# All score products in 64-column tiles of the PE array, and the first pair's maximum written into its rows by PE, ACT and DVE

## The chip, the cores and the metric

One Trainium2 chip runs the kernel as one program on its 8 cores. The metric is the device time of the slowest core in microseconds (us), the median of several runs. Engines are named as in the profile: PE is TensorE (PEld its weight loads), DVE is VectorE, ACT is ScalarE, POOL is GpSimd, SP is SyncE, which here only issues DMAs. A "q" behind an engine (SPq, ACTq) means that engine's DMA queue.

## The reference

```python
# x: (4, 1024, 128) f32; W_qkv: (16, 128, 24); W_out: (16, 8, 128)
def attn(x):                       # 16 heads of 8, causal
    q, k, v = split(einsum('bsd,ndh->bnsh', x, W_qkv), 3)
    a = softmax(q @ k.T * 8**-0.5 + mask)
    out = (a @ v).reshape(B, -1, S)
    return einsum('bds,nhd->bsd', out, W_out)
def ffn(x):                        # x_prev is x shifted by one row of S
    xr, xk = mu_r*x + (1-mu_r)*x_prev, mu_k*x + (1-mu_k)*x_prev
    return sigmoid(xr @ W_r.T) * (square(relu(xk @ W_k.T)) @ W_v.T)
x = x + attn(layernorm(x))
x = x + ffn(layernorm(x))
```

## The kernel before

Two cores share one batch row. Each has all 1024 keys (8 tiles of 128) and 512 queries of its own (8 groups of 64, `P = 64`, `Q = 512`). Heads are worked off in 8 pairs.

**The operands of the scores.** Each head has a block of `qa` (128 partitions x 512 queries) and of `ka` (128 x 1024 keys), both bf16. Rows 0 to 71 hold the products of three bf16 parts of q and k, rows 72 to 79 mask rows. From row 80 on (`MASK_ROWS`) `ka` is all ones and `qa` zero, but for three rows of `qa` that take the negated maximum of each query, in three bf16 parts: a product over all 128 rows then gives score minus maximum. Heads 0 and 1 are put together by PE (`place`, L874), heads 2 to 9 and 10 to 15 by two batches of 20 DMAs each on SP's queue (L360, L382; semaphores `qk_in`).

**First pass** (`first_pass(f)`, 72 chunks, 9 to a pair): the scores of 64 queries of the pair's two heads side by side on 128 partitions, two products a chunk or four (L896), each 64 columns wide (`128*64` in the profile: 128 rows of the array, 64 of its columns), e = 0 into partitions 0 to 63 and e = 1 into 64 to 127. In 5 of 9 chunks one product with all 128 columns (L903) adds the causal mask of the diagonal. A chunk goes into one of three banks (`bank1`), and DVE takes its maxima (L672). When the ninth chunk of a pair is read, DVE joins and splits the maxima (L681 to L698, `MAX_STAGES`).

**The maximum's way.** PE transposes the split maxima into the bank `shared` (`transpose_max`, L910), ACT copies them to `max_rows` (`copy_max`, L503), and two DMAs bring them into `qa` (`place_max`, L344): on ACT's queue for pairs 0 and 1, on SP's for the others. They count on `max_in[p % 2]`. SP's second batch waits for `max_in[0]`, that is for pair 0's maximum to have landed (L371).

**Second pass** (`second(n)`, 72 steps, 9 to a pair): the same scores the other way round, keys on partitions. One or two products (L1007), the weights 128 keys of `ka`, all 128 columns of the array, moving 512 queries of `qa` in all, into one of three banks (`bank2`). ACT takes the exponential (L568, semaphore `exp_done`), POOL masks the diagonal (L472), and sets of four chunks are multiplied with the values in 32-column tiles (L986) into `acc`. When a unit of four heads is full, ACT copies `acc` (L561), PE transposes it (L993), and DVE divides by the sums (L708, L718).

**Order.** PE's order is written out: `FILL` up to the first 16 chunks; then, for each two steps n and n+1: `second(n)`, `second(n+1)`, the first-pass chunks of both, `events(n)`, `events(n+1)` (transposes of a maximum or of outputs, the row before, and `values`). `FILL` also holds the scores of the query just before the core's own ("scores 0", "scores 1", L923 and L924, read by DVE in L730), which the second layer needs. The bank `acc` takes the projected values first (L859, evacuated by ACT, `v_ready`), later the row before, then the outputs. After step 53 no first-pass chunk is left; after step 71 the second layer follows as one chain.

Of the kernel before, what the change touches and what calls it, by code (L numbers as in the profile page):

```python
# [31 lines left out]
P = 64  # L32
# [6 lines left out]
PARTS = 3  # L39
PRODUCT_ROWS = PARTS * PARTS * H  # L40
MASK_ROWS = PRODUCT_ROWS + T
VW = 32
SCALE = H ** -0.5
EPS = 1e-5
# [62 lines left out]
for _u in range(UNITS):  # L107
    for _k in range(SETS):
# [3 lines left out]

FILL = ([("rows", b) for b in range(4)]
        + [("first", 0), ("first", 1), ("rows", 4), ("first", 2), ("first", 3), ("rows", 5)]
        + [("first", f) for f in range(4, CHUNKS)] + ["values", "before", "max"]
        + [("first", f) for f in range(CHUNKS, AHEAD)])

FP_AT = {}
# [27 lines left out]
def build(nc, x_keys, x_own, x_before, w_qkv, w_rest, mu, key_rows, query_rows, sel, before_rows, consts, out):  # L146
    ctx = ExitStack()
    with ctx:
# [117 lines left out]
        b_values_ready = sem("b_values_ready")  # L266
        b_rstd_ready = sem("b_rstd_ready")
        before_ready = sem("before_ready")
        s1_full = sem("s1_full")
        s1_read = sem("s1_read")  # L270
        max_ready = sem("max_ready")
# [61 lines left out]
        def wait_placed(eng, last):  # L333
# [2 lines left out]
                eng.wait_ge(sel_by_dve, sum(b <= last for b in by_dve))  # L336
            eng.wait_ge(sel_by_act, sum(b not in by_dve for b in range(last + 1)))

        def place_max(eng, p):

            eng.wait_ge(shared_read, reads(f"MAX{p}"))
            for e in range(2):
                dst = qa[MASK_ROWS:MASK_ROWS + PARTS, 2 * p + e, :].rearrange("a (j q) -> a j q", q=P)
                eng.dma_start(dst, max_rows[:, p % 2, P * e:P * e + P]).then_inc(max_in[p % 2], 16)  # L344

        @block.sync
        def _(sp):
# [20 lines left out]
            for r, (first, end) in enumerate(BATCHES):  # L368
                sp.wait_ge(cleared_by_pool, 2 * (r + 1))
                if r:  # L370
                    sp.wait_ge(max_in[0], 32)  # L371
                load_mask_rows(first, end, qk_in[r])
                for n, part_ready in enumerate((hi_ready, mid_ready, lo_ready)):
                    for side in range(2):
                        if r == 0 and n < 2:
                            sp.wait_ge(part_ready, 3 if side else 2)
                        elif r == 0:
                            sp.wait_ge(*((last_lo_ready, 1) if side else (lo_ready, 2)))
                        for m in range(PARTS):
                            at = PARTS * m + n if side else PARTS * n + m  # L380
                            src = (q_parts, k_parts)[side]
                            sp.dma_start((qa, ka)[side][at:PRODUCT_ROWS:PARTS * PARTS, first:end, :],  # L382
                                         src[H * first:H * end, n, :]).then_inc(qk_in[r], 16)
# [114 lines left out]
        def _(act):  # L498
# [4 lines left out]
                return s.activation(dst, src, ACT.Copy)  # L503

            def copy_max(p):
                if p >= 2:
                    act.wait_ge(max_in[p % 2], 32 * (p // 2))
                evacuate_shared(f"MAX{p}", max_rows[:, p % 2, :],
                                shared[0:PARTS * T, 0:64].bitcast(BF16)).then_inc(shared_read, 1)
                if p < MAX_BY_SYNC:  # L510
                    place_max(act, p)
# [31 lines left out]
            s.activation(w_sum[:, :], shared[:, 0:D], ACT.Copy).then_inc(shared_read, 1)  # L543
            copy_values(0)
            copy_values(1)
            copy_max(0)

            wait_before(act, "bias")
            for u in range(2):
# [49 lines left out]
        def _(dve):  # L599
# [156 lines left out]
            for f in range(AHEAD):  # L756
                first_pass_read(f)
                if f == CHUNKS - 1:
                    work_on_before("scores 0")
                    work_on_before("scores 1")  # L760
            for n in range(STEPS):
# [67 lines left out]
        def _(pe):  # L829
# [48 lines left out]
            def first_pass(f):  # L878
# [19 lines left out]
                if ends:  # L898

                    if f < CHUNKS:  # L900
                        pe.wait_ge(filled, 6)
                    places = bank[:, :].rearrange("p (a c) -> p a c", c=P)[:, ends[0] // P::7 - ends[0] // P or 1, :]
                    last = mm(places, ident_b[:, :], later_own[:, :].unsqueeze(1).broadcast_to([128, len(ends), P]),  # L903
                              start=False, stop=True)
                last.then_inc(s1_full, 1)

            def transpose_max(p):
                wait_shared(pe, f"MAX{p}")
                pe.wait_ge(max_split, p + 1)
                nc.tensor.transpose(shared[0:PARTS * T, 0:64].bitcast(BF16), max_parts[:, p % 2, :],  # L910
                                    ident_b[:, :]).then_inc(shared_full, 1)

            def do_before(what):

# [45 lines left out]
            for step in FILL:  # L960
                if step == "values":
                    project_values(1)
                elif step == "before":
                    do_before("scores 0").then_inc(b_full, 1)
                    do_before("scores 1").then_inc(b_full, 1)
                elif step == "max":
                    pe.wait_ge(filled, 2)
                    transpose_max(0)
                elif step[0] == "rows":
                    place(step[1])  # L970
                else:
# [25 lines left out]
            def second(n):  # L997

                if n % CHUNKS == 0:
                    p = n // CHUNKS  # L1000
                    pe.wait_ge(max_in[p % 2], 32 * (p // 2 + 1))
                if n >= RING:
                    pe.wait_ge(exp_done, n - RING + 1)
                elif n:
                    pe.wait_ge(b_exp, n)
                for h, i, q0, count, at in second_pass(n):
                    last = mm(bank2[n % RING][:, at:at + count], ka[:, h, 128 * i:128 * i + 128],  # L1007
                              qa[:, h, q0:q0 + count], start=True, stop=True)
                last.then_inc(s2_full, 1)

            def events(n):
# [144 lines left out]
```

## Time and profile before

| | us |
|---|---|
| median of 3 runs | 122.69 (122.65 to 122.71) |
| profiled execution, own time | 123.69 |
| its span (slowest core, core 6) | 121.6 |
| spans of the 8 cores | 118.7 to 121.6 |
| busy: PE / DVE / ACT / POOL | 109.8 / 82.2 / 57.5 / 48.5 |

The span goes from the first to the last instruction of a core; the execution's own time is 2.1 us above its longest span. Times in the profile are counted from the span's start. PE's busy time is modelled from pipelined products, so what a product costs is read from one start to the next and not from its duration.

### The profile page before, as it was taken

Reading aid. Unit: us, or ns where it says so; the run is one execution under the profiler, and the core shown is the slowest. Engines: PE = TensorE matmul, PEld = TensorE weight load, DVE = VectorE, ACT = ScalarE, POOL = GpSimd, SP = SyncE. Lnnn points to the kernel's source line nnn. Section 1 sums busy time; section 2 is a strip of 40 time slices with the busy share of each in tenths; the row PEclk is TensorE's granted clock in tenths of the full one; section 3 lists DMA queues with packets and bytes.
Section 4 is the critical chain, followed back from the end, with each engine's and each line's share of the span. In section 5 each row is a group of like instructions: output and inputs, shape, how many; then the busy total and the mean of one; then the engine's idle time right before and its main releaser. Section 6 shows DMA issues by size and latency. Waiting matters only on the chain.

```text
span 121.6 us, 2466 instructions; the slowest of 8 cores (118.7 to 121.6 us)
## 1 busy us (share of the span) xinstructions
PE 109.8 (90%) x888; PEld 58.7 (48%) x888; DVE 82.2 (68%) x228; ACT 57.5 (47%) x113; POOL 48.5 (40%) x110
## 2 busy tenths in 40 slices
PE   4998996994899999999999999999999889799880
PEld 4996631351225573334434434444354425399750
DVE  5882798895969839988569987479951202085552
ACT  4032532410433545643379743479657995411530
POOL 7599989950010212212123324136326353604000
PEclk9999999999756999999999999999999999999998
DMA  2990334433054332000000000000000000000002
GB/s 71 229 252 32 47 109 140 144 81 111 16 88 119 104 100 66 3 1 1 5 1 4 0 7 0 0 1 6 0 5 2 0 5 0 0 0 5 0 0 86
DMA packets 4651, 5.60 MB, mean 46 GB/s; under 512 B 1208, under 2 KB 2984, under 8 KB 4640
## 3 DMA queue, kind: packets, MB, share of 16 engines
q1 hardware_dynamic: 4532, 5.44, 16.8%
q8 instruction: 7, 0.11, 0.4%
q14 instruction: 4, 0.03, 0.1%
q10 hardware_dynamic: 108, 0.01, 0.1%
HBM read 2.04 MB, written 0.26 MB: 19 GB/s over the span
## 4 chain that ended last, share of the span: by engine, by line
PE 66%; DVE 10%; SPq 10%; ACT 4%; issue 3%; DMA 3%; POOL 1%; DVEq 0%; POOLq 0%; ACTq 0%
PE acc L986 15%; PE scores L896 14%; PE scores L1007 13%; SPq L382 10%; PE shared L834 7%; DVE part_max L672 5%; PE scores L903 4%; DMA ka<-k_parts 3%; PE shared L993 3%; ACT probs L568 2%; PE acc L941 2%; PE acc L934 1%; PE shared L910 1%; PE scores L849 1%; PE scores L1070 1%
## 5 line engine op out<-in xcount | busy, mean ns | idle before, releaser
L672 DVE TENSOR_REDUCE part_max<-scores 128x1 f32<-128x512 f32 (+1 forms) x72 | 46.5, 682 | 12.0 <-PE scores L903 9.0
L568 ACT ACTIVATE probs<-scores 128x512 f32<-128x512 f32 x72 | 38.9, 610 | 24.0 <-PE scores L1007 22.4
L472 POOL TENSOR_SCALAR_AFFINE_SELECT probs<-probs 128x128 f32<-128x128 f32 (+1 forms) x72 | 20.4, 283 | 54.3 <-ACT probs L568 54.2
L896 PE MATMUL scores<-ka,qa 128*64 128x512 bf16 (+3 forms) x192 | 27.9, 356 | 3.8 <-DMA ka<-k_parts 1.5
L1007 PE MATMUL scores<-qa,ka 128*128 128x64 bf16 (+7 forms) x128 | 23.5, 294 | 0.9 <-ACT probs L568 0.5
L986 PE MATMUL acc<-probs,va 128*32 128x512 f32 (+7 forms) x256 | 19.4, 412 | 0.0
L1007 PEld LDWEIGHTS scores<-qa,ka 128*128 128x128 bf16 x128 | 9.1, 99 | 13.5 <-ACT probs L568 7.4
L896 PEld LDWEIGHTS scores<-ka,qa 128*64 128x64 bf16 x192 | 8.2, 110 | 15.0 <-issue 7.0
L986 PEld LDWEIGHTS acc<-probs,va 128*32 128x32 f32 x256 | 6.6, 109 | 6.9 <-issue 4.7
L834 PE MATMUL shared<-ident 128*128 128x128 f32 x44 | 8.1, 372 | 1.6 <-POOL ident L399 1.6
L903 PE MATMUL scores<-later_own,ident_b 128*128 128x128 bf16 (+1 forms) x40 | 9.0, 225 | 0.0
L834 PEld LDWEIGHTS shared<-ident 128*128 128x128 f32 x44 | 7.9, 284 | 1.6 <-POOL ident L399 1.6
L903 PEld LDWEIGHTS scores<-later_own,ident_b 128*128 128x128 bf16 x40 | 3.9, 96 | 9.6 <-issue 9.6
L834 PE MATMUL scores<-ident 128*128 128x128 f32 x48 | 5.8, 277 | 0.0
L708 DVE RECIPROCAL inv<-shared 128x16 f32<-128x16 f32 x7 | 1.8, 253 | 5.9 <-PE shared L993 5.9
L407 POOL TENSOR_TENSOR rstd<-var_eps,minus_half 128x4 f32<-128x4 f32 x3 | 3.1, 1019 | 6.5 <-DVE var_eps L613 6.5
L834 PEld LDWEIGHTS scores<-ident 128*128 128x128 f32 x48 | 5.5, 192 | 0.1
L416 POOL MEMSET ka<- 64x3072 f32 x2 | 5.5, 2735 | 0.1
L993 PE MATMUL shared<-ident,oT 128*128 128x128 f32 x28 | 4.4, 280 | 0.9 <-ACT oT L561 0.9
L561 ACT ACTIVATE oT<-acc 128x512 f32<-128x512 f32 x8 | 4.3, 597 | 1.6 <-PE acc L986 1.6
L531 ACT ACTIVATE ka<-scores 72x512 bf16<-72x512 f32 x3 | 1.8, 593 | 5.1 <-PE scores L874 5.1
L718 DVE TENSOR_TENSOR att<-shared,inv 64x64 f32<-64x64 f32 x14 | 3.8, 270 | 0.3
(145 smaller groups left out, 117.8 us busy)
## 6 DMA issues: line engine op xcount, KB each, us to landing
ka<-k_parts SPq DMA_DIRECT2D x9, 128.0 KB
ka<-k_parts SPq DMA_DIRECT2D x9, 96.0 KB
qa<-q_parts SPq DMA_DIRECT2D x9, 64.0 KB
x<-x_keys SPq DMA_DIRECT2D x2, 256.0 KB, 3.7
qa<-q_parts SPq DMA_DIRECT2D x9, 48.0 KB
wr<-w_rest SPq DMA_DIRECT2D x1, 256.0 KB
x<-x_own SPq DMA_DIRECT2D x1, 256.0 KB, 4.9
out_x<-y SPq DMA_DIRECT2D x2, 128.0 KB, 1.8
```

What stands on the lines that cost most here:

```text
L382: sp.dma_start((qa, ka)[side][at:PRODUCT_ROWS:PARTS * PARTS, first:end, :], src[H * first:H * end, n, :]).then_inc(qk_in[r], 16)
L416: g.memset(rows[64:128, first:end, :].bitcast(F32), fill).then_inc(cleared_by_pool, 1)
L472: g.affine_select(out=cols, in_=cols, compare_op=ALU.is_ge, fill=0.0, base=OWN, pattern=[[0, len(places)], [1, P]], channel_multiplier=-1) ...
L561: s.activation(oT[:, js, :, :], src.unsqueeze(2).broadcast_to([128, 4, 2, P]), ACT.Copy).then_inc(acc_read, 1)
L568: s.activation(probs[:, n % PSLOTS, :], bank2[n % RING][:, :], ACT.Exp, scale=SCALE).then_inc(exp_done, 1)
L672: v.reduce_max(dst, src, AX.X).then_inc(s1_read, 1)
L834: mm(bank[:, 0:128], ident[:, :], ident[:, :], start=True, stop=True)
L896: last = mm(bank[P * e:P * e + P, at:at + n], qa[:, 2 * p + e, P * j:P * j + P], ka[:, 2 * p + e, k0:k0 + n], start=at == 0, stop=not ends)
L903: last = mm(places, ident_b[:, :], later_own[:, :].unsqueeze(1).broadcast_to([128, len(ends), P]), start=False, stop=True)
L986: last = mm(acc[VW * h:VW * h + VW, q0:q0 + count], va[:, GH * u + h, i, :], probs[:, n % PSLOTS, at:at + count], start=k == 0, stop=k == ...
L993: last = nc.tensor.transpose(bank[:, 128 * j:128 * j + 128], oT[:, 4 * half + j, :, :].rearrange("p e q -> p (e q)"), ident[:, :])
L1007: last = mm(bank2[n % RING][:, at:at + count], ka[:, h, 128 * i:128 * i + 128], qa[:, h, q0:q0 + count], start=True, stop=True)
```

## The change

Four things change. (1) In `second(n)` each product is made as two, with 64 keys as weights each: e = 0 into partitions 0 to 63 of the bank, e = 1 into 64 to 127. (2) The mask product of the first pass is made as two with 64 columns in the same way. (3) Pair 0's maximum no longer goes by transpose, copy and DMA: PE multiplies the split maxima into partitions 96 to 98 of `shared` (head 0) and `acc` (head 1), 16 small products, and ACT and DVE copy one head's three rows each into `qa`. For it "scores 1" moves behind the maximum in `FILL`. The three rows of all pairs now start at row 96 (`MAX_ROW`) in place of 80. (4) SP's second batch waits only until ACT has read pair 0's maximum.

```diff
+MAX_ROW = 96
-        + [("first", f) for f in range(4, CHUNKS)] + ["values", "before", "max"]
+        + [("first", f) for f in range(4, CHUNKS)] + ["values", ("before", 0), "max", ("before", 1)]
...
-                dst = qa[MASK_ROWS:MASK_ROWS + PARTS, 2 * p + e, :].rearrange("a (j q) -> a j q", q=P)
+                dst = qa[MAX_ROW:MAX_ROW + PARTS, 2 * p + e, :].rearrange("a (j q) -> a j q", q=P)
...
                 if r:
-                    sp.wait_ge(max_in[0], 32)
+                    sp.wait_ge(shared_read, reads("MAX0"))
...
-            copy_max(0)
+            evacuate_shared("MAX0", qa[MAX_ROW:MAX_ROW + PARTS, 0, :],
+                            shared[MAX_ROW:MAX_ROW + PARTS, :]).then_inc(shared_read, 1)
...
                 if f == CHUNKS - 1:
+                    dve.wait_ge(shared_full, USE["MAX0"] + 1)
+                    v.tensor_copy(qa[MAX_ROW:MAX_ROW + PARTS, 1, :],
+                                  acc[MAX_ROW:MAX_ROW + PARTS, :]).then_inc(first_max_placed, 1)
                     work_on_before("scores 0")
                     work_on_before("scores 1")
...
-                    last = mm(places, ident_b[:, :], later_own[:, :].unsqueeze(1).broadcast_to([128, len(ends), P]),
-                              start=False, stop=True)
+                    for e in range(2):
+                        last = mm(places[P * e:P * e + P, :, :], ident_b[:, 0:P],
+                                  later_own[:, :].unsqueeze(1).broadcast_to([128, len(ends), P]),
+                                  start=False, stop=True)
...
+            def place_first_max():
+
+                wait_shared(pe, "MAX0")
+                pe.wait_ge(v_ready, 2)
+                pe.wait_ge(max_split, 1)
+                for j in range(T):
+                    for e, bank in enumerate((shared, acc)):
+                        last = mm(bank[MAX_ROW:MAX_ROW + PARTS, P * j:P * j + P],
+                                  max_parts[:, 0, j:PARTS * T:T], ident_b[:, P * e:P * e + P], start=True, stop=True)
+                last.then_inc(shared_full, 1)
...
-                    pe.wait_ge(max_in[p % 2], 32 * (p // 2 + 1))
+                    if p == 0:
+                        pe.wait_ge(shared_read, reads("MAX0"))
+                        pe.wait_ge(first_max_placed, 1)
+                    else:
+                        pe.wait_ge(max_in[p % 2], max_copies(p))
...
-                    last = mm(bank2[n % RING][:, at:at + count], ka[:, h, 128 * i:128 * i + 128],
-                              qa[:, h, q0:q0 + count], start=True, stop=True)
+                    for e in range(2):
+                        k0 = 128 * i + P * e
+                        last = mm(bank2[n % RING][P * e:P * e + P, at:at + count], ka[:, h, k0:k0 + P],
+                                  qa[:, h, q0:q0 + count], start=True, stop=True)
```

PE's instructions for steps 24 and 25, with the chunks and the values that follow them. A row gives line, destination and sources, then the rows of the output partitions (which is the width of the tile of the array) by the columns that stream. Before:

```order
L1007 MATMUL scores_0<-qa,ka 128x512
L1007 MATMUL scores_1<-qa,ka 128x512
L896 MATMUL scores_0<-ka,qa 64x128 x2
L896 MATMUL scores_0<-ka,qa 64x384 x2
L903 MATMUL scores_0<-later_own,ident_b 128x2x64
L896 MATMUL scores_1<-ka,qa 64x256 x4
L903 MATMUL scores_1<-later_own,ident_b 128x2x64
L986 MATMUL acc<-probs,va 32x320 x4
```

The same place of the changed kernel (its lines are numbered otherwise: L1035 is the second pass, L906 and L914 the first, L1008 the values):

```order
L1035 MATMUL scores_0<-qa,ka 64x512 x2
L1035 MATMUL scores_1<-qa,ka 64x512 x2
L906 MATMUL scores_0<-ka,qa 64x128 x2
L906 MATMUL scores_0<-ka,qa 64x384 x2
L914 MATMUL scores_0<-later_own,ident_b 64x2x64 x2
L906 MATMUL scores_1<-ka,qa 64x256 x4
L914 MATMUL scores_1<-later_own,ident_b 64x2x64 x2
L1008 MATMUL acc<-probs,va 32x320 x4
```

Nothing changes its place; from L1035 to the last L914 all products now have one width. PE at the end of the first nine chunks, before:

```order
L859 MATMUL acc<-w,xT 128x128 x4
L923 MATMUL scores_1<-k_whole,q_blocks 128x512
L924 MATMUL scores_1<-masks_before 128x512
L923 MATMUL scores_2<-k_whole,q_blocks 128x512
L924 MATMUL scores_2<-masks_before 128x512
L910 MATMUL shared<-ident_b,max_parts 24x128
L896 MATMUL scores_0<-ka,qa 64x512 x2
```

And after; the two L932 rows stand there eight times before the second L946 and L947 follow:

```order
L869 MATMUL acc<-w,xT 128x128 x4
L946 MATMUL scores_1<-k_whole,q_blocks 128x512
L947 MATMUL scores_1<-masks_before 128x512
L932 MATMUL shared<-ident_b,max_parts 3x64
L932 MATMUL acc<-ident_b,max_parts 3x64
```

The maximum has moved ahead of "scores 1", and one product has become 16. DVE at the same place, after the change, where L705 is the last piece of the split maxima and L737 the read of "scores 0" and "scores 1":

```order
L705 TENSOR_TENSOR max_parts<-max_rest,max_parts 128x8
L767 CAST qa<-acc 3x512
L737 TENSOR_REDUCE b_max<-scores_1 128x1
L737 TENSOR_REDUCE b_max<-scores_2 128x1
L740 TENSOR_REDUCE b_max<-b_max 128x1
L742 TENSOR_SCALAR b_bias<-b_max 128x1
```

L767 is new there; the rest stood behind each other before.

## Rows read from the trace of the kernel before

**Rows 1.** The page: busy time by engine (its part 1).

```profile
PE 109.8 (90%) x888; PEld 58.7 (48%) x888; DVE 82.2 (68%) x228; ACT 57.5 (47%) x113; POOL 48.5 (40%) x110
```

**Rows 2.** The cores: span and mean granted clock.

```profile
core 1: 120.3 us, clock 0.997
...
core 6: 121.6 us, clock 0.967
```

**Rows 3.** The page: chain that ended last, by engine.

```profile
PE 66%; DVE 10%; SPq 10%; ACT 4%; issue 3%; DMA 3%; POOL 1%; DVEq 0%; POOLq 0%; ACTq 0%
```

**Rows 4.** Stretches of core 6: busy us (instructions) by engine, clock, DMA.

```profile
58.00:64.00 6.00, 6.00 (x60) 2.39 (x60) 3.41 (x9) 3.57 (x8) 1.37 (x5) 1.00 0.02 3
64.00:70.00 6.00, 5.95 (x50) 2.69 (x50) 5.78 (x16) 5.11 (x11) 2.27 (x8) 1.00 0.01 2
70.00:76.00 6.00, 6.00 (x64) 2.48 (x56) 4.95 (x15) 2.27 (x5) 2.30 (x7) 1.00 0.02 4
```

**Rows 5.** PE in order of time, core 6: start, us, engine, line, operation.

```profile
61.01 0.41 PE L896 MATMUL scores<-ka,qa 128*64 128x384 bf16 x4
61.35 0.23 PE L903 MATMUL scores<-later_own,ident_b 128*128 128x128 bf16 x1
61.51 0.41 PE L896 MATMUL scores<-ka,qa 128*64 128x512 bf16 x2
61.85 0.23 PE L910 MATMUL shared<-ident_b,max_parts 128*24 128x128 bf16 x1
61.86 0.65 PE L986 MATMUL acc<-probs,va 128*32 128x256 f32 x8
62.44 0.61 PE L1007 MATMUL scores<-qa,ka 128*128 128x384 bf16 x4
62.98 0.62 PE L896 MATMUL scores<-ka,qa 128*64 128x512 bf16 x4
63.53 0.61 PE L1007 MATMUL scores<-qa,ka 128*128 128x320 bf16 x4
```

**Rows 6.** Groups by line and shape, core 6: busy us, mean ns, idle before.

```profile
L1007 PEld LDWEIGHTS scores<-qa,ka 128*128 128x128 bf16 x128 | 9.1, 99 | 13.5 <-ACT probs L568 7.4 <-issue 3.4 <-DMA qa<-max_rows 0.3
L896 PEld LDWEIGHTS scores<-ka,qa 128*64 128x64 bf16 x192 | 8.2, 110 | 15.0 <-issue 7.0 <-DVE part_max L672 6.3
```

**Rows 7.** DVE in order of time, core 6: in brackets its idle time before.

```profile
45.43 1.29 DVE L672 TENSOR_REDUCE part_max<-scores 128x8 f32<-128x512 f32 x2 [2.00 <-PE scores L903]
...
54.12 1.29 DVE L672 TENSOR_REDUCE part_max<-scores 128x1 f32<-128x512 f32 x2 [0.35 <-PE scores L896]
...
59.07 1.29 DVE L672 TENSOR_REDUCE part_max<-scores 128x8 f32<-128x512 f32 x2 [1.07 <-PE scores L903]
61.62 1.29 DVE L672 TENSOR_REDUCE part_max<-scores 128x8 f32<-128x512 f32 x2 [1.26 <-PE scores L903]
...
63.43 1.29 DVE L672 TENSOR_REDUCE part_max<-scores 128x1 f32<-128x512 f32 x2 [0.27 <-PE scores L896]
...
79.39 1.29 DVE L672 TENSOR_REDUCE part_max<-scores 128x8 f32<-128x512 f32 x2 [1.26 <-PE scores L903]
```

**Rows 8.** All engines around the first maximum, core 6.

```profile
27.09 1.13 PE L923 MATMUL scores<-k_whole,q_blocks 128*128 128x512 f32 x2
27.33 0.17 DVE L698 TENSOR_TENSOR max_parts<-max_rest,max_parts 128x8 bf16<-128x8 f32 x1
28.57 0.69 DVE L730 TENSOR_REDUCE b_max<-scores 128x1 f32<-128x512 f32 x1 [0.47 <-PE scores L924]
29.02 2.09 ACTq L344 DMA_DIRECT2D qa<-max_rows  x2
29.48 0.15 DVE L735 TENSOR_SCALAR b_bias<-b_max 128x1 f32<-128x1 f32 x1
30.22 0.84 PE L896 MATMUL scores<-ka,qa 128*64 128x512 bf16 x6 [1.53 <-DMA ka<-k_parts]
32.27 0.28 SPq L360 DMA_DIRECT2D ka<-key_rows  x1
```

## What the change was forecast to do

> **What bounds the kernel now.** I looked at the cores first: the profiled core 6 has span 121.6 and a mean clock of 0.967, core 1, never throttled, still 120.3 [rows 2]. So the bound is not the throttle. The page then says PE is busy 90% of the span, DVE 68% [rows 1], and PE's work is 66% of the chain that ended last, DVE 10%, SP's queue and the DMA behind it 13% [rows 3]. A 90% share is an average, so I read the stretches. From 58 to 76 us PE never pauses, while DVE is busy 3.41, 5.78 and 4.95 of each 6 us and ACT 3.57, 5.11 and 2.27 [rows 4]. The pattern repeats every 17.77 us, one unit of four heads (the same chunk is read at 61.62 and at 79.39) [rows 7]. PE sets the pace, except from 64 to 70, where DVE is nearly full. Sums below are made for core 6; its execution took 123.69 in all, 1.0 above the median of 122.69, and I subtract the gain from the median.
>
> **What PE's time consists of.** Starts in order show it [rows 5]. Four L896 products of 512 columns take from 62.98 to 63.53, 0.55; two of them from 61.51 to 61.85, 0.34. One more pair costs 0.21, so the two products of a pair, in different halves of the array, run side by side. The rest of the 0.34, 0.13, comes once for each group. L1007's four products (384 and 128 columns, twice: 1024 columns one after another) take 62.44 to 62.98, 0.54, of which 1024 columns at the same rate are 0.42: again 0.12 over. L903, 128 columns, takes 0.16, of which 0.05 streams: 0.11 over. But from L910 to L986, whose tiles are both 32 wide, there are only 0.01. The 0.11 to 0.13 is thus the price of a change of tile width, and a 128-wide product of N columns takes as long as a pair of 64-wide ones of N columns.
>
> **The change, part by part.**
>
> *Width.* L1007 and L903 become pairs as wide as L896. Their streaming time stays. I counted changes of width in both orders: 149 before, 69 after, and in one unit of four heads 38 before and 15 after. In the block shown before L986, six changes become two. 23 x 0.115 is 2.6 us less for PE in 17.77, leaving 15.1. DVE's busy time in the 18 us is 14.1 [rows 4], so DVE does not become the bound on average, but it does from 64 to 70. So I followed what DVE waits for, since a shorter PE time helps only where DVE is waiting:
> - Before the chunk at 45.43, DVE waited 2.00 [rows 7]. PE has eight vanishing changes between the chunk that DVE last freed and this one: 8 x 0.115 = 0.9, all inside the wait. Gain 0.9.
> - Between 54.12 and 63.43 DVE waits five times for PE, 3.4 us together (first and last 0.35 and 0.27, the two largest 1.07 and 1.26) [rows 7]. Thirteen changes vanish, 1.5, and entering a 64-wide group costs 0.01 more than a 128-wide one (0.13 against 0.12), five times. Gain 1.4.
> - 64 to 70: DVE idle 0.22 in all [rows 4]. Seven changes vanish, but DVE can't follow. Gain 0.1.
> - The next light part up to 81.2 repeats the one before (1.26 again at 79.39) [rows 7]. Gain 1.4.
> - 81 to 88 repeats 64 to 70 and ends the first pass. Gain 0.
> - After 88 nothing but second pass, values and transposes alternates. Here L993 and the row before (128 wide, five groups), which stood behind a 128-wide L1007 without a change, get one: 5 x 0.12 = 0.6 on PE, mostly under ACT's exponentials. Cost 0.2.
> - A maximum of a later pair still comes by DMA, and one of these waits is already visible, 0.3 [rows 6]. Its length is fixed while PE's work beside it shrinks. Cost 0.2.
>
> *Loads.* 128 loads of 128 columns become 256 of 64, 40 of L903 become 80. A load takes 99 ns at 128 columns, 110 at 64 [rows 6]. In L896's groups the second pair follows the first at 0.21 although its two loads take 110, so they are hidden behind the pair before. I take 0 for them; for a 64-column product, which streams only 0.03, I allow nothing but keep 16 x 0.05 = 0.8 for the range. A rule of the Trainium skill speaks against this part (TensorEngine Tiling (Array Packing), Restrictions and Gotchas): tiling by columns switches off the fast weight load. The trace agrees in kind, half the columns load 11 ns slower; taken as visible for 128 products it would be 1.4 us of the gain, hidden it is nothing.
>
> *First maximum.* The split maximum is ready at 27.50 [rows 8]. The transpose stood behind "scores 1", which began at 27.09; now 16 products of 64 columns come first. Below: 16 x 0.03 + one change = 0.55; above: 16 unhidden loads of 0.11 = 1.8. I take the low one, since the products follow the pattern of a load behind a product. They end near 28.1, with their results read from 28.2. DVE gets a copy of 512 elements a partition, priced as the 0.69 of L730, and only then reads "scores 0" (0.6, overlapping) and "scores 1". The second read starts at about 29.5 in place of 28.57, and everything behind it ends 1.07 later as before (28.57 to 29.63): 30.6. What waits behind is chunk 9. Its products start at 30.22, because head 2's rows come by DMA until then, and PE, with "scores 1" moved to 28.1 and 1.4 long, is free at 29.5. DVE so becomes free about when chunk 9 is there. Cost 0 on core 6, 0.1 on core 1. Without the cover of that DMA it would be 1.0. With the upper price of the products it is 1.2. ACT loses 2.09 us of DMA issue and a transpose's copy and gets a copy of 512 columns; its next work waits for DVE's 30.6, so 0. SP's second batch starts near 29 and not at 32.27; nothing needs it before chunk 45 near 61.5, so 0, with a bound of 0.3 if it slows the tail of the first batch, which ends at 30.2.
>
> Sum: -0.9 - 1.4 - 0.1 - 1.4 + 0.2 + 0.2 + 0 = -3.4. From 122.69: **119.3**.
>
> **Rivals.**
> - *DVE and PE mesh worse* (0.14). The banks allow PE three chunks of lead. If the dense parts stretch, the light parts lose what they gave, and only the 0.9 and half of 2.8 remain: 2.3 less 0.4, and 0.5 for first products: 121.3. For: 5.78 of 6 us. Against: 3.4 us of wait in the light parts.
> - *All of it pays* (0.12). Two units at 2.6, 0.9 ahead, 0.4 back: 5.7, or 117.0. For: PE never pauses from 58 to 76 [rows 4]. Against: DVE's full parts.
> - *The sequencer can't feed the pairs* (0.05). The densest group in these rows is L986 with eight products in 0.58 (61.86 to 62.44), 73 ns each [rows 5]. If that is all that PE's queue is fed, a block of the light parts, with six products more than before (36 for 30, as the trace counts them), gives back 6 x 0.073 = 0.44, which is what its four vanished changes (0.46) bring. Both light parts' 2.8 go, only the first 0.9 less the costs is left: 122.2. Against: the two products of a pair start together, as their 0.21 shows. The skill (TensorE: Matmul & The Clock Gate, "Wait — 56ns, not 53.3ns?") has about 62 ns for each product when firmware decodes, and none of it when hardware does.
> - *Slower: the second half of each product is not free* (0.09). Place: the pairs of L1007, about 80 in the PE-bound stretches. The gain of 3.4 is gone at 43 ns a pair. One visible load of 110 ns each makes 8.8, so 122.69 + 8.8 - 3.4 = 128.1. For: both halves read the same `qa` columns, which L896's halves (two heads) don't do. Against: L896's second pair at 0.21.
> - *The first maximum delays chunk 9 on all cores* (part of the first rival): +1.2, 120.5.
>
> **How the numbers follow.** Forecast as above 0.60, between 118.0 and 120.6 (the bounds 0.8 and 0.5 on one side, a dense part that gives 0.6 each on the other). The rivals in order 0.14, 0.12, 0.05, 0.09. The range 117.0 to 121.3 leaves out the last two and a part of the first. Within 0.2% (about what a measurement of this kernel can tell from none) come only the edges of the second and third cases: 0.05. Slower 0.09, faster 0.86.
>
> **What would show it.** Right: L1007's groups of four (now eight) still about 0.42 plus at most one change; L1007 to L896 to L903 to L896 without gaps; DVE's waits between 54 and 63 down from 3.4 to about 2; the unit's period near 16.2; chunk 9 first read near 30.7. Wrong: a unit's period that stays near 17.8, DVE free after 31.5 ahead of chunk 9, pairs of L1007 that start apart, or PE waiting for DVE through more than the dense parts.

## The result, and the profile after

The changed kernel takes 118.84 us at the median against 122.70: a ratio of 0.9683, with a 95% interval of 0.9660 to 0.9706. The forecast was 119.3 with a range of 117.0 to 121.3, so time and sign came out. The sum behind it did not: one part is wrong and one is missing, each of about 1.1 us and with opposite signs. That they cancel is luck. Both are found below. One run of each kernel, at 133.33 us before and at 128.37 after (there with two cores at a mean clock of 0.83), fell in a slower state that some executions show whatever the kernel, and such runs are left out here and below.

The busy time, from part 1 of the changed kernel's page (to set beside [rows 1]):

```profile
PE 102.0 (87%) x1071; PEld 59.8 (51%) x1071; DVE 82.7 (71%) x229; ACT 57.2 (49%) x113; POOL 48.3 (41%) x110
```

PE has 183 instructions more and 7.8 us less to do (6.7 less than in a second trace of the kernel before, told below, where it is 108.7); DVE hardly changes. The chain that ended last, by engine (beside [rows 3]):

```profile
PE 49%; DVE 30%; ACT 8%; issue 5%; DMA 3%; POOL 2%; DVEq 0%; ACTq 0%
```

PE's share falls from 66% to 49% and DVE's rises from 10% to 30%. Most of that rise is not the work of the widths. max_only, told below, keeps them and has PE 55%, DVE 29%. The chain of [rows 3] ran through SP's queue up to chunk 9 (SPq 10%), where that of an undisturbed core of either kernel runs through DVE. From 42 to 90 us, where the widths work, DVE has 5.7 us of the chain on core 1 of a second trace of the kernel before and 8.0 on core 3 of the changed one, PE 38.7 and 31.9. The same block of PE as in [rows 5], in time order on core 3 of the changed kernel:

```profile
57.32 0.39 PE L906 MATMUL scores<-ka,qa 128*64 128x384 bf16 x4
57.54 0.22 PE L914 MATMUL scores<-later_own,ident_b 128*64 128x128 bf16 x2
57.60 0.38 PE L906 MATMUL scores<-ka,qa 128*64 128x512 bf16 x2
57.91 0.23 PE L922 MATMUL shared<-ident_b,max_parts 128*24 128x128 bf16 x1
57.92 0.65 PE L1008 MATMUL acc<-probs,va 128*32 128x256 f32 x8
58.50 0.63 PE L1035 MATMUL scores<-qa,ka 128*64 128x384 bf16 x8
58.96 0.60 PE L906 MATMUL scores<-ka,qa 128*64 128x512 bf16 x4
59.39 0.62 PE L1035 MATMUL scores<-qa,ka 128*64 128x320 bf16 x8
```

From the L906 group to L922 it is now 0.59 where it was 0.84, and the two groups behind L1008 take 0.46 and 0.43 where they took 0.54 and 0.55. Two changes of width are gone in each piece: 0.12 us each in the first, 0.10 in the second, where eight loads replace four.

DVE's waits on the same core, in brackets as in [rows 7]:

```profile
42.88 1.29 DVE L679 TENSOR_REDUCE part_max<-scores 128x8 f32<-128x512 f32 x2 [1.33 <-PE scores L914]
51.39 1.29 DVE L679 TENSOR_REDUCE part_max<-scores 128x1 f32<-128x512 f32 x2 [0.25 <-PE scores L906]
53.62 0.69 DVE L679 TENSOR_REDUCE part_max<-scores 128x1 f32<-128x512 f32 x1 [0.20 <-PE scores L914]
55.70 1.29 DVE L679 TENSOR_REDUCE part_max<-scores 128x8 f32<-128x512 f32 x2 [0.64 <-PE scores L914]
57.81 1.29 DVE L679 TENSOR_REDUCE part_max<-scores 128x8 f32<-128x512 f32 x2 [0.82 <-PE scores L914]
...
73.98 1.29 DVE L679 TENSOR_REDUCE part_max<-scores 128x8 f32<-128x512 f32 x2 [0.82 <-PE scores L914]
```

The five waits of 3.4 us are four of 1.9 us, and a unit lasts 73.98 - 57.81 = 16.17 us in place of 17.77. Both were forecast (about 2, and 16.2).

The first maximum is another matter. DVE on core 3 of the changed kernel:

```profile
27.99 0.70 DVE L767 CAST qa<-acc 3x512 bf16<-3x512 f32 x1 [0.81 <-PE acc L932]
...
29.36 0.69 DVE L737 TENSOR_REDUCE b_max<-scores 128x1 f32<-128x512 f32 x1
...
30.35 1.28 DVE L679 TENSOR_REDUCE part_max<-scores 128x1 f32<-128x512 f32 x2
```

The last row is chunk 9's first read. The forecast said near 30.7, which is also where core 6 of the kernel before had it. For the kernel before, core 0 of the very trace that I had read says otherwise:

```profile
28.25 0.69 DVE L730 TENSOR_REDUCE b_max<-scores 128x1 f32<-128x512 f32 x1 [0.47 <-PE scores L924]
...
29.24 1.88 DVE L672 TENSOR_REDUCE part_max<-scores 128x1 f32<-128x512 f32 x3
```

There chunk 9 is read at 29.24, as soon as the bias is issued. On core 6 its products had waited 1.53 for the DMA until 30.22 [rows 8]; that wait was the cover under which I had put the detour of the first maximum. In that trace cores 0, 2 and 3 read chunk 9 with no wait, the other five after a wait. Which of the two is the rule was the first question for the chip.

### The profile page after: what moved, and what is told of

Its sections match the earlier page's. It is cut to its first block, busy times and chain, and to the rows that moved or that the text cites. A ratio compares the mean times of both kernels' runs of the same rounds, so it can differ in the third digit from the quotient of the medians.

```text
span 116.7 us, 2832 instructions; the slowest of 8 cores (116.0 to 116.7 us)
## 1 busy us (share of the span) xinstructions
PE 102.0 (87%) x1071; PEld 59.8 (51%) x1071; DVE 82.7 (71%) x229; ACT 57.2 (49%) x113; POOL 48.3 (41%) x110
## 4 chain that ended last, share of the span: by engine, by line
PE 49%; DVE 30%; ACT 8%; issue 5%; DMA 3%; POOL 2%; DVEq 0%; ACTq 0%
PE acc L1008 15%; DVE part_max L679 12%; PE scores L1035 11%; PE scores L906 9%; ACT probs L575 4%; DMA x<-x_keys 3%; PE shared L1015 2%; ACT oT L568 2%; DVE stats L611 2%; DVE k_parts L650 2%; POOL rstd L413 2%; DVE rest L648 2%; PE acc L964 2%; PE scores L884 1%; DVE att L725 1%
## 5 line engine op out<-in xcount | busy, mean ns | idle before, releaser
L906 PE MATMUL scores<-ka,qa 128*64 128x512 bf16 (+3 forms) x192 | 25.3, 344 | 5.0 <-DVE part_max L679 3.6
L1035 PE MATMUL scores<-qa,ka 128*64 128x512 bf16 (+7 forms) x256 | 24.1, 296 | 1.1 <-ACT probs L575 0.7
L1008 PE MATMUL acc<-probs,va 128*32 128x512 f32 (+7 forms) x256 | 19.4, 412 | 0.0
L1035 PEld LDWEIGHTS scores<-qa,ka 128*64 128x64 bf16 x256 | 10.7, 110 | 13.3 <-ACT probs L575 6.3
L906 PEld LDWEIGHTS scores<-ka,qa 128*64 128x64 bf16 x192 | 9.4, 113 | 14.4 <-DVE part_max L679 9.8
L1008 PEld LDWEIGHTS acc<-probs,va 128*32 128x32 f32 x256 | 6.6, 109 | 7.3 <-issue 4.7
L914 PE MATMUL scores<-later_own,ident_b 128*64 128x128 bf16 (+1 forms) x80 | 9.1, 217 | 0.0
L844 PE MATMUL shared<-ident 128*128 128x128 f32 x44 | 6.9, 333 | 1.6 <-POOL ident L405 1.6
L844 PEld LDWEIGHTS shared<-ident 128*128 128x128 f32 x44 | 6.7, 246 | 1.6 <-POOL ident L405 1.6
L914 PEld LDWEIGHTS scores<-later_own,ident_b 128*64 128x64 bf16 x80 | 5.0, 115 | 0.6
L1015 PEld LDWEIGHTS shared<-ident,oT 128*128 128x128 f32 x28 | 2.9, 140 | 2.9 <-issue 1.7
```

The lines of the kernel that those rows point to most:

```text
L844: mm(bank[:, 0:128], ident[:, :], ident[:, :], start=True, stop=True)
L906: last = mm(bank[P * e:P * e + P, at:at + n], qa[:, 2 * p + e, P * j:P * j + P], ka[:, 2 * p + e, k0:k0 + n], start=at == 0, stop=not ends)
L914: last = mm(places[P * e:P * e + P, :, :], ident_b[:, 0:P], later_own[:, :].unsqueeze(1).broadcast_to([128, len(ends), P]), start=False, s ...
L1008: last = mm(acc[VW * h:VW * h + VW, q0:q0 + count], va[:, GH * u + h, i, :], probs[:, n % PSLOTS, at:at + count], start=k == 0, stop=k == ...
L1015: last = nc.tensor.transpose(bank[:, 128 * j:128 * j + 128], oT[:, 4 * half + j, :, :].rearrange("p e q -> p (e q)"), ident[:, :])
L1035: last = mm(bank2[n % RING][P * e:P * e + P, at:at + count], ka[:, h, k0:k0 + P], qa[:, h, q0:q0 + count], start=True, stop=True)
```

## Experiments

The theory in two parts. (1) All of the gain comes from changes of tile width that are gone. (2) The new way of the first maximum costs about 1.1 us, hidden by nothing as a rule. The rivals: the DMA that is gone carries part of the gain; the wide shape itself, not the change between shapes, is what costs; the copy on DVE, not PE's detour, is what delays chunk 9.

A table of all of them comes first, since they are read against each other. "Shortest core" is the smallest span among the eight in the profiled execution, with a mean clock of 0.994 or more; "read of chunk 9" is the start of that DVE read on the same core, and "rest" the difference. "Changes" counts changes of tile width in PE's order. The runs were made in three sets, each with its own runs of the kernel before (medians 122.76, 122.69, 123.15); the changed kernel's ratio is of an earlier set.

| kernel | changes | median us | ratio (95%) | shortest core | read of chunk 9 | rest |
|---|---|---|---|---|---|---|
| before_again | 149 | 122.26, one run | | 118.7 | 29.2 | 89.5 |
| changed kernel | 69 | 118.84 | 0.968 (0.966 to 0.971) | 116.0 | 30.4 | 85.6 |
| widths_only | 68 | 117.78 | 0.962 (0.955 to 0.968) | 115.0 | 29.4 | 85.6 |
| max_only | 150 | 123.69 | 1.009 (1.005 to 1.013) | 119.9 | 30.4 | 89.5 |
| mask_wide | 136 | 122.99 | 1.002 (0.998 to 1.006) | 119.1 | 30.4 | 88.8 |
| second_wide | 91 | 119.57 | 0.975 (0.970 to 0.980) | 116.6 | 30.3 | 86.3 |
| act_both | 69 | 118.69 | 0.969 (0.961 to 0.976) | 116.0 | 30.3 | 85.6 |
| act_both_late | 68 | 117.41 | 0.958 (0.952 to 0.964) | 114.9 | 29.3 | 85.6 |
| dve_late | 68 | 118.83 | 0.969 (0.962 to 0.976) | 115.7 | 30.1 | 85.6 |
| dummy_64 | 69 | 120.30 | 0.982 (0.970 to 0.993) | 117.1 | 30.3 | 86.8 |
| dummy_128 | 182 | 126.70 | 1.034 (1.022 to 1.045) | 123.5 | 30.4 | 93.2 |
| light_48 | 61 | 117.23 | 0.959 (0.944 to 0.974) | 114.3 | 29.3 | 85.0 |

The two columns at the right come apart cleanly: the widths move only "rest", the way of the first maximum moves only "read of chunk 9".

**The two halves of the change.** widths_only is the kernel before with this alone (and the same for L903):

```diff
                 for h, i, q0, count, at in second_pass(n):
-                    last = mm(bank2[n % RING][:, at:at + count], ka[:, h, 128 * i:128 * i + 128],
-                              qa[:, h, q0:q0 + count], start=True, stop=True)
+                    for e in range(2):
+                        k0 = 128 * i + P * e
+                        last = mm(bank2[n % RING][P * e:P * e + P, at:at + count], ka[:, h, k0:k0 + P],
+                                  qa[:, h, q0:q0 + count], start=True, stop=True)
```

> The kernel before with the scores and the mask products in tiles 64 columns wide, and nothing else of the change: the first pair's maximum goes into its rows by DMA as before. TensorE then has 68 changes of tile width in place of 149 (the changed kernel has 69). Theory (the gain is the changes of width that are gone): nearly the whole gain, 118.8 to 119.4 us, a unit of 16.2 us in the DVE waits, batch 0 of the second K/V load landing near 30.2 as in the kernel before. Rival (a good part of the gain is the DMA that is gone and what it lets go earlier on SP): 120.0 to 121.5 us.

Measured 117.78, below the whole change and below what both theories had. The rest is 85.6, as in the changed kernel, and chunk 9 is read at 29.2 to 29.7, by core. The widths alone are worth more than the whole.

max_only has the other half: MAX_ROW, place_first_max, the two copies, SP's wait and the order of FILL, and keeps the widths.

> The kernel before with the first pair's maximum put into its rows by TensorE, ScalarE and VectorE, and every tile as wide as before: 150 changes of width. Theory: the maximum's way by DMA cost nothing that the end sees, 122.4 to 122.9 us, though the first batch may land earlier. Rival (the DMA's removal carries a share of the gain): 121.2 to 122.2 us. A third outcome, that the copies on VectorE cost what they take there (0.5 to 0.8 us), gives 123.2 to 123.5.

Measured 123.69, slower by 0.9%: my number missed, the third outcome is nearest. DVE of core 1 shows the same rows as the changed kernel:

```profile
28.02 0.70 DVE L767 CAST qa<-acc 3x512 bf16<-3x512 f32 x1 [0.81 <-PE acc L930]
...
30.38 0.68 DVE L679 TENSOR_REDUCE part_max<-scores 128x1 f32<-128x512 f32 x1
```

Since the rest is 89.5 with and without it, what the first maximum costs is its 1.1 us at chunk 9 and nothing later. The DMA that is gone gives nothing back.

**Is the late landing the rule?**

> The kernel before once more, for a second trace: in its first one the second K/V load's batch 0 landed between 28.6 and 30.2, by core, and in the trace of each of the first three experiments at 28.1 to 29.1. Theory (that late landing belonged to that execution and hid the way through the engines, 1.1 us dearer than the DMA): batch 0 lands at 28.1 to 28.7 on all cores, chunk 9 is first read within 0.1 us of the end of the bias at 29.3 to 29.8, a core with the clock at full speed has a span of 118.7 to 119.2. Rival (the kernel before really lands late and the change or its widths bring the landing forward): 29.5 or later on most cores, chunk 9 read right after it.

The second trace decides for the theory. PE of its core 1:

```profile
28.40 0.84 PE L896 MATMUL scores<-ka,qa 128*64 128x512 bf16 x6
```

Chunk 9's products start at 28.40 with no wait for a DMA, against 30.22 and a wait of 1.53 in [rows 8], and DVE reads them at 29.23 behind the bias. On all eight cores the read follows the end of the bias within 0.15 us. The landings, 28.0 to 28.9 by core, are 28.6 to 30.2 in the first trace. They are late in some traces of changed kernels too (28.8 to 30.2 in dummy_64, 29.1 to 30.5 in dve_late), so neither the widths nor the placing decide it. Part of it begins at the issue. The five cores of the first trace on which DVE waited for chunk 9 each have three issues of this batch that took 2.7 to 3.5 us together, and in dve_late the last three took 2.3 to 2.8, where in the second trace no three took more than 2.24. What stretches them was not found.

**PE's detour or DVE's copy?** Three kernels move one at a time. act_both takes the copy from DVE:

```diff
+            s.activation(qa[MAX_ROW:MAX_ROW + PARTS, 1, :], acc[MAX_ROW:MAX_ROW + PARTS, :],
+                         ACT.Copy).then_inc(first_max_placed, 1)
...
-                    dve.wait_ge(shared_full, USE["MAX0"] + 1)
-                    v.tensor_copy(qa[MAX_ROW:MAX_ROW + PARTS, 1, :],
-                                  acc[MAX_ROW:MAX_ROW + PARTS, :]).then_inc(first_max_placed, 1)
```

> The changed kernel with both copies of the first maximum on ScalarE, one behind the other, and none on VectorE. Theory (what costs 1.1 us of the maximum's way is TensorE's detour between the two score products of the row before, a wait of 0.44 for the split maximum and 0.6 of products: scores 1 comes at 29.6 in place of 28.2): it comes as late as before, so the gain is at most 0.1 to 0.2 us, cores at full clock at 115.8 to 116.1 and a time of 118.5 to 118.9. Rival (the copy on VectorE, 0.70 us and its wait of 0.81, is what costs): 0.7 us or more faster, 117.4 to 118.1.

Measured 118.69, no gain. DVE of core 0 now waits where it copied, for the same thing:

```profile
29.35 0.69 DVE L739 TENSOR_REDUCE b_max<-scores 128x1 f32<-128x512 f32 x1 [1.58 <-PE scores L946]
```

act_both_late also moves the placing products behind "scores 1":

```diff
-    + ["values", ("before", 0), "max", ("before", 1)]
+    + ["values", ("before", 0), ("before", 1), "max"]
```

> The changed kernel with both copies on ScalarE and the products that place the maximum behind both score products of the row before. Theory (TensorE's detour is the cost): scores 1 at 28.2 again, the bias ends at 29.3, chunk 9 is first read at 29.2 to 29.4, and the whole 1.1 us come back: cores at full clock at 114.8 to 115.2, a time of 117.5 to 117.9, level with the kernel whose widths alone are changed. Rival (the products now stand ahead of the chunks 9 and on, 0.6 us, and take their place as the delay): 118.0 to 118.5.

Measured 117.41, and on DVE of core 0:

```profile
28.27 0.69 DVE L739 TENSOR_REDUCE b_max<-scores 128x1 f32<-128x512 f32 x1 [0.50 <-PE scores L946]
...
29.25 0.68 DVE L681 TENSOR_REDUCE part_max<-scores 128x1 f32<-128x512 f32 x1
```

The second read is back at 28.27 and chunk 9's at 29.25. So the delay was PE's detour in front of "scores 1": its rows in the changed kernel's core 3 are these, of 16 products the first and the last, and the product behind them:

```profile
27.33 0.19 PE L932 MATMUL shared<-ident_b,max_parts 128*3 128x64 bf16 x1 [0.47 <-DVE max_parts L705]
...
27.76 0.19 PE L932 MATMUL acc<-ident_b,max_parts 128*3 128x64 bf16 x1
27.88 1.12 PE L946 MATMUL scores<-k_whole,q_blocks 128*128 128x512 f32 x2
```

A wait of 0.47 for the split maximum and 0.55 of products. The forecast had the products at 0.55 and the second read 0.9 later (29.5 for 28.57); it is 1.1 later (29.36 for 28.25).

dve_late has the same order on PE and leaves the copy on DVE, behind the reads of the row before.

> The changed kernel with the placing products behind both score products of the row before, as in the one above, and VectorE's copy kept, behind its reads of those scores. Theory (VectorE is full from chunk 9 on, so a copy of 0.70 us ahead of chunk 9 costs its length whatever the order): the bias ends at 29.3, chunk 9 is first read 0.7 later, 29.9 to 30.1, cores at full clock at 115.5 to 115.8, a time of 118.2 to 118.5: half of the 1.1 to 1.4 us come back. Rival (the copy is free once TensorE is not late): as the one above, 117.5 to 117.9.

Measured 118.83. The shortest core, 115.7, and chunk 9's read at 30.08 are as expected; the median is 0.3 above the expectation, in an experiment whose trace has late landings. Its DVE rows on core 1:

```profile
29.35 0.70 DVE L769 CAST qa<-acc 3x512 bf16<-3x512 f32 x1
30.08 0.69 DVE L679 TENSOR_REDUCE part_max<-scores 128x1 f32<-128x512 f32 x1
```

The copy costs its 0.7 when DVE would otherwise be at chunk 9, and nothing while DVE waits for PE anyhow, as in the changed kernel.

**The price of a change of width.** mask_wide takes the changed kernel and makes L914's product one of 128 columns again, as L903 was; second_wide does it for the products of the second pass.

> The changed kernel with the mask product alone 128 columns wide again: 136 changes of width in place of 69, fewer products (809 for 849). Theory (each change 0.11 to 0.13 us on TensorE, of which about 0.05 reaches the end, as 80 changes gave 3.9 us): 67 more changes give 3.3 us back, 121.2 to 122.3 us. Rival (what gained is the second pass's shape, not the count of changes): 119.0 to 119.8 us.

> The changed kernel with the products of the second pass (the score products that the second exponential reads) 128 columns wide again: 91 changes in place of 69. Theory: 22 more changes at 0.05 us each at the end give 1.1 us back, 119.5 to 120.5 us; if all pay 0.12, 121.4. Rival (the wide shape's cheaper stream of products, with weights that load faster and half as many products, outweighs its changes): 118.3 to 118.9 us.

mask_wide: 122.99, so 67 changes undo the gain; on the shortest cores the rest is 3.2 longer, 0.047 for each, as expected, and the median adds 0.7 to the expectation's end. PE of its core 3, at the block shown above:

```profile
58.65 0.39 PE L906 MATMUL scores<-ka,qa 128*64 128x384 bf16 x4
58.97 0.23 PE L913 MATMUL scores<-later_own,ident_b 128*128 128x128 bf16 x1
59.13 0.41 PE L906 MATMUL scores<-ka,qa 128*64 128x512 bf16 x2
59.47 0.23 PE L920 MATMUL shared<-ident_b,max_parts 128*24 128x128 bf16 x1
```

0.82 from the first to the last in place of 0.59: two changes, 0.115 each. second_wide: 119.57, within the expectation, 0.03 for each of 22 changes. By "rest" the kernels stand in the order of their counts, and where a product was added, dummy_64, it costs something of its own.

dummy_128 and its control dummy_64 add a product of 2 columns ahead of each second-pass group, whose result the group overwrites; they differ in its width alone:

```diff
+                mm(bank2[n % RING][:, 0:2], ident_b[:, :], ident_b[:, 0:2], start=True, stop=True)
```

> The changed kernel with one product of 2 columns added ahead of each of the 72 second-pass groups, in a tile 128 columns wide, into a place that the group's own products overwrite: 182 changes of width in place of 69, 921 products for 849. Theory (a change costs TensorE 0.11 to 0.13 us and reaches the end at 0.047 each, as the 67 changes of the wide mask product did): 113 more changes give 5.3 us at the end, cores at full clock near 121.3, a time of 123 to 126; if every one pays in full, 130. Rival (what the widths bring is the shape of the large products themselves, not the changes between them): the 72 small products alone, at most 0.03 us each as in the changed kernel's rows of 3 rows by 64 columns, 0 to 1 us: 118.7 to 119.9.

> The same 72 products of 2 columns, in a tile 64 columns wide, so that the number of changes stays 69: the control for the one above. Theory: 72 products at 0.03 us each or less beside TensorE's other work, 0 to 0.5 us at the end, 118.6 to 119.4. Rival (each added product costs what the wide one costs, 0.1 us or more, through its weights or its place in the queue): above 121.

Measured 126.70 and 120.30. Both are above what I expected, since an added product costs 1.1/72 = 0.016 us at the end even without a change, and a change 6.4/113 = 0.057. The rival, that changes are free, is out: same products, same place, 6.4 us apart. Two groups in a row of dummy_128, core 1:

```profile
60.98 0.18 PE L1032 MATMUL scores<-ident_b 128*128 128x2 bf16 x1
61.09 0.41 PE L1036 MATMUL scores<-qa,ka 128*64 128x384 bf16 x4
61.43 0.18 PE L1032 MATMUL scores<-ident_b 128*128 128x2 bf16 x1
61.54 0.41 PE L1036 MATMUL scores<-qa,ka 128*64 128x384 bf16 x4
61.78 0.59 PE L906 MATMUL scores<-ka,qa 128*64 128x512 bf16 x3
```

and of dummy_64, core 1:

```profile
59.18 0.19 PE L1032 MATMUL scores<-ident_b 128*64 128x2 bf16 x1
...
59.45 0.17 PE L1032 MATMUL scores<-ident_b 128*64 128x2 bf16 x1
...
59.64 0.38 PE L906 MATMUL scores<-ka,qa 128*64 128x512 bf16 x1
...
59.70 0.59 PE L906 MATMUL scores<-ka,qa 128*64 128x512 bf16 x3
```

0.80 us from the first product of 2 columns to L906 against 0.46 to 0.52, since here the first L906 product starts 0.06 ahead of the others. Three changes (out of 128, into it, out of it) are 0.28 to 0.34, or 0.09 to 0.11 each beyond what the control's narrow product costs.

The Trainium skill (TensorEngine Tiling (Array Packing), Tiling Modes, Key Properties) says that changing the tiling mode drains the TensorE. The trace agrees as far as it shows: a change between tiles of 64 and 128 columns adds 0.09 to 0.12 us between two products, whichever way it goes. That this time is a drain, no row tells.

**A better version.** light_48 is act_both_late with the second pass wide again from step 48 on:

```diff
                 for h, i, q0, count, at in second_pass(n):
+                    if n >= 48:
+                        last = mm(bank2[n % RING][:, at:at + count], ka[:, h, 128 * i:128 * i + 128],
+                                  qa[:, h, q0:q0 + count], start=True, stop=True)
+                        continue
                     for e in range(2):
```

> The kernel with both copies on ScalarE and the placing products last (117.4 us), with the second-pass products of steps 48 to 71 in tiles 128 columns wide again, where the first pass is over and no VectorE read waits for TensorE: 61 changes in place of 68. Theory (in this stretch the wide tile needs half as many products and the narrow one saves no changes; from step 54's exponential to the last the changed kernel takes 12.0 us and the one with the whole second pass wide 11.6): 0.3 to 0.5 us faster, cores at full clock at 114.4 to 114.6, a time of 116.9 to 117.2. Rival (the stretch is bound by ScalarE's exponentials, and the width doesn't reach the end): 117.2 to 117.6, no change.

Measured 117.23. Its runs reach from 116.78 to 118.05, so against act_both_late (117.18 to 117.55) the times alone don't separate; the shortest core does, 114.3 against 114.9. The exponentials of ScalarE show the place. act_both_late, core 0, step 54 and step 71:

```profile
84.95 1.08 ACT L577 ACTIVATE probs<-scores 128x512 f32<-128x512 f32 x2 [0.35 <-PE scores L1034]
...
96.47 1.09 ACT L577 ACTIVATE probs<-scores 128x512 f32<-128x512 f32 x2 [1.06 <-PE scores L1034]
```

light_48, core 0, the same two groups:

```profile
84.80 1.09 ACT L577 ACTIVATE probs<-scores 128x512 f32<-128x512 f32 x2 [0.34 <-PE scores L1033]
...
95.90 1.08 ACT L577 ACTIVATE probs<-scores 128x512 f32<-128x512 f32 x2 [0.89 <-PE scores L1033]
```

11.52 us against 11.10 between them. Both versions beat the changed kernel.

## Why the prediction was right, and where it was not

Stage by stage, with an undisturbed core of each kernel (before_again core 1, changed kernel core 3), by the starts of the same reads and exponentials. Light parts are the stretches in which DVE waits for PE, dense parts those in which DVE is nearly full:

| term | forecast us | measured us |
|---|---|---|
| wait of 2.00 ahead of the chunk at 45.43 | -0.9 | -0.9 |
| from there through the first light and dense part | -1.5 | -1.6 |
| second light part and the dense part after it | -1.4 | -1.6 |
| after the first pass, with the DMA of the maxima | +0.4 | +0.2 |
| first maximum | 0 to +0.1 | +1.1 |
| clock of the slowest core | no term | about -1.1 |
| sum | -3.4 | -3.9 |

**Changes of width: right in price and in place.** A change cost 0.09 to 0.12 in all pieces above, and the reasoning "only where DVE waits" gave the waits, the period and the -3.8 up to the end of the first pass (-4.1 measured). Some half of a change's price reached the end (0.047 to 0.057, in second_wide 0.03), as the DVE-bound stretches forecast. The wait of 2.00 is 1.33 now, 0.7 less and not 0.9; the other 0.2 came out of the wait ahead of it. The rival "all of it pays" (117.0) is out: the rest fell by 3.9, not by 5.7.

**The loads: right.** L1035's loads take 109 ns for 99 in [rows 6]; its group with the one behind it gives 0.20 for two changes, so at most 0.04 of 0.24 shows. The sequencer rival and the rival of the second half are out by the same rows.

**The light end: right in sign.** From step 54's exponential to step 71's it was 100.33 - 89.23 = 11.10 in the kernel before and 97.57 - 86.06 = 11.51 in the changed one. second_wide has 11.10 there again. PE's rows for steps with L973 (128 columns wide) between two groups of the second pass show where it comes from: with the narrow pass the two groups' starts are 0.87 apart (88.60 and 89.47, changed kernel, core 3), with the wide one 0.64 (89.49 and 90.13, second_wide, core 1). These are two added changes, 0.23. A group of 448 columns without an added change takes 0.56 in place of 0.54, so the pairs themselves cost little. light_48, with seven changes less than act_both_late, takes the 0.4 back; a gain of 0.2 just ahead of it makes the net +0.2.

**The first maximum: the step that failed.** The working had the detour right to 0.2 us, with the bias ending near 30.6 for 29.63, 1.0 late (measured 1.1), and then set it to zero: "PE, with "scores 1" moved to 28.1 and 1.4 long, is free at 29.5. DVE so becomes free about when chunk 9 is there. Cost 0 on core 6, 0.1 on core 1." The cover was a DMA landing of one execution, on the cores on which it was late; core 0 of the same trace had none. In the second trace chunk 9's products stand ready at 28.40, and the whole delay reaches the end. The text named that price ("Without the cover of that DMA it would be 1.0") and folded it into a rival instead of reading a third core. With it the sum would have been -2.4.

**The clock: the term that was missing.** The forecast took the gain from one core and subtracted it from a median over slowest cores. It had asked whether the throttle bounds the kernel, found a core without it at 120.3 us, and left it out. But the slowest core is mostly one whose granted clock dropped for a while after chunk 9. Core 4 of before_again, in stretches as in [rows 4]:

```profile
30.00:32.00 2.00, 1.53 (x8) 0.53 (x8) 2.00 (x5) 1.13 (x2) 0.00 (x0) 0.89 0.02 3
32.00:34.00 2.00, 2.00 (x12) 0.60 (x11) 1.75 (x3) 0.77 (x3) 0.00 (x0) 0.50 0.31 67
34.00:36.00 2.00, 2.00 (x16) 0.96 (x13) 1.38 (x2) 0.45 (x1) 0.48 (x2) 0.76 0.54 80
```

and core 2 of the changed kernel:

```profile
30.00:32.00 2.00, 0.82 (x8) 0.20 (x6) 1.93 (x6) 1.27 (x2) 0.00 (x0) 1.00 0.54 83
32.00:34.00 2.00, 1.74 (x16) 0.77 (x18) 2.00 (x4) 0.00 (x0) 0.00 (x0) 0.69 0.41 108
34.00:36.00 2.00, 2.00 (x18) 1.13 (x14) 1.57 (x4) 1.09 (x2) 0.48 (x2) 0.50 0.37 120
```

The clock is at 1.2 GHz (0.50) for about 3.5 us in both, after PE had waited for DVE's reads. The mean clock of such a core is 0.985 or 0.986. The cores of before_again and of the changed kernel:

```profile
core 1: 118.7 us, clock 0.998
...
core 4: 120.2 us, clock 0.986
```

```profile
core 3: 116.0 us, clock 0.998
core 4: 116.7 us, clock 0.985
```

That is 1.5 us in the one and 0.7 in the other, of which 0.2 to 0.3 each is a later chunk 9. There is also a drop about twice as long, with a mean clock near 0.97. Core 6 of the first trace has it, still at 1.2 GHz here:

```profile
36.00:38.00 2.00, 2.00 (x11) 1.06 (x12) 1.82 (x6) 0.00 (x0) 0.19 (x1) 0.50 0.43 127
```

Of the 18 runs of the kernel before in the first set, eleven have a core near 0.97, and it is the slowest one, at 120.5 us or more. The slowest core of the 18 is 120.6 at the median, 1.9 above 118.7. In the changed kernel's three runs no core is near 0.97, and the slowest is 116.7 or 116.8, 0.7 to 0.8 above 116.0. The difference of 1.1 carries the -2.8 of the shortest cores to the -3.85 of the medians. So it has two parts: the short drop costs less, about 0.7 us above the shortest core in place of 1.2 (16 such cores of the first set have a median of 119.95), and the long one, 2.0 above it (15 cores, median 120.7), doesn't come.

No experiment was made for this alone, but the others tell what it goes with. With the mask product 128 wide, 32 of 50 runs have a core near 0.97 (18 of 30 of the kernel before, 6 of 10 of max_only, 8 of 10 of mask_wide, whose second pass is narrow). With it 64 wide it is 1 of 35, in dve_late, also among the kernels with a wide second pass or with 182 changes. So it goes with the wide mask product in the first pass, and not with the new way of the first maximum or with the count of changes. How is open: the two cores on which a trace shows the long drop also had late landings (chunk 9 read at 30.67 and 31.08), but core 1 of the first trace, with 30.82, had no drop.

## What to carry to other kernels

A row of changes between tile widths on TensorE is a cost of its own, some 0.1 us each; count them in the engine's order, and price them only where another engine waits. A cover that is itself a DMA landing must be read on all cores, and if possible in a second execution, before a new cost is put under it. And an insertion on TensorE belongs behind the product that the next reader waits for, even when its own input is ready earlier.

## What the hardware showed unasked

- The start of chunk 9 was set, on the cores on which it came late, by a transfer whose landing moved between 28.0 and 30.5 us from execution to execution and core to core, with programs that issue it alike.
- The granted clock dropped to 1.2 GHz for about 3.5 us, or about twice as long, after chunk 9, on different cores in each execution. The short drop left a core some 1.2 us above the shortest one in the kernel before and 0.7 in the changed one; the long drop came in 32 of 50 runs with a wide mask product and in 1 of 35 with a narrow one.
- Products with 3 rows by 64 columns start 0.03 us apart on TensorE (16 from 27.33 to 27.76), although each is shown as 0.19 long.
